# Roots of a layer norm moved in ScalarE's order, four tiles' rows given to VectorE, and a product stage over four PSUM banks instead of two

### What does this kernel compute?

```python
x = x + L1_gnn(layernorm(x))          # third block

def L1_gnn(x):
    h = x @ W_in + b_in
    for l in range(3):
        agg = segment_sum(h[src], dst, n) / deg
        h = relu(agg @ W_agg[l] + h @ W_self[l] + b_hid[l])
    return h @ W_out + b_out
```

### What does the change do?

ScalarE takes the second part's root right after it has copied tile 7 out and ahead of the eviction of chunk 1, and the third part's root ahead of tile 12's copy instead of tile 20's; the loads of W_agg, which stand beside that root, move with it. GpSimd normalises tiles 0 to 15 instead of 0 to 19, VectorE 16 to 24 instead of 20 to 24, and VectorE takes the third part's deviation after tile 19. The Z products go round banks 0 to 3 instead of 0 and 1, and the waits on the count of Z_lo are set for four.

```diff
+SHARED, ROOT_AT = 16, 12
...
-                for n in range(part.start, part.stop):
+                for n in range(part.start, min(part.stop, SHARED)):
...
-                    pe.wait_ge(z_ev, l * T + free(t, t))
+                    pe.wait_ge(z_ev, l * T + (t + 1))
                     for k in range(2):
-                        last = mm(bank[t % 2][0:P, 0:D], tile_cols(k, t), Wagg[...], start=k == 0, stop=k == 1)
+                        last = mm(bank[t % 4][0:P, 0:D], tile_cols(k, t), Wagg[...], start=k == 0, stop=k == 1)
                     last.then_inc(z_mm, 1)
-                pe.wait_ge(z_ev, l * T + (T + 2))
+                pe.wait_ge(z_ev, l * T + (T + 4))
...
             for n in range(T):
-                if n == PARTS[1].start:
-                    root_of(PARTS[1], 5)
-                if n == PARTS[2].start:
+                if n == ROOT_AT:
                     root_of(PARTS[2], 6)
                     act.wait_ge(pre_acc, sums_upto(4 * BLOCKS))
                     act.wait_ge(pre_st, 64 * KEPT)
                     for l in range(3):
                         act.dma_start(Wagg[:, l, :, :], ...)
                 copy_n(n)
+                if n == PARTS[0].stop - 1:
+                    root_of(PARTS[1], 5)
                 for g in chunks_behind(n):
                     chunk_in(g)
...
-                    fn(Z_hi[:, t, :], bank[t % 2][0:P, 0:D], ACT.Copy).then_inc(z_hi, 1)
+                    fn(Z_hi[:, t, :], bank[t % 4][0:P, 0:D], ACT.Copy).then_inc(z_hi, 1)
...
-            deviation(PARTS[2], 6)
             N2 = NORM[2]
-            for n in range(PARTS[2].start, T):
+            for n in range(SHARED, T):
+                if n == PARTS[2].start:
+                    deviation(PARTS[2], 6)
                 dve.wait_ge(N2["xn"], n)
...
-            dve.sem_inc(z_ev, 2)
+            dve.sem_inc(z_ev, 4)
...
-                    tt(Z_lo[:, t, :], bank[t % 2][0:P, 0:D], Z_hi[:, t, :].bitcast(FP32), ALU.subtract).then_inc(z_ev, 1)
+                    tt(Z_lo[:, t, :], bank[t % 4][0:P, 0:D], Z_hi[:, t, :].bitcast(FP32), ALU.subtract).then_inc(z_ev, 1)
```

More of the change, by code:

```diff
@@ L1227, in _ @@
                 for t in range(T):
-                    pe.wait_ge(z_ev, l * T + free(t, t))
+                    pe.wait_ge(z_ev, l * T + (t + 1))
                     for k in range(2):
-                        last = mm(bank[t % 2][0:P, 0:D], tile_cols(k, t), Wagg[:, bass.ds(l, 1), k, :].rearrange("p o n -> p (o n)"), start=k == 0, stop=k == 1)
+                        last = mm(bank[t % 4][0:P, 0:D], tile_cols(k, t), Wagg[:, bass.ds(l, 1), k, :].rearrange("p o n -> p (o n)"), start=k == 0, stop=k == 1)
                     last.then_inc(z_mm, 1)
-                pe.wait_ge(z_ev, l * T + (T + 2))
+                pe.wait_ge(z_ev, l * T + (T + 4))
                 pe.wait_ge(ld_wself, l * 16 + 16)
```

### Where does the old version spend its time?

The page is one execution under the profiler, slowest core; times in us unless marked ns, Lnnn a source line. Parts: engine busy times, 40 slices in busy tenths (PEclk is TensorE's granted clock), DMA queues, the critical chain, the costliest instruction groups (busy, mean ns, idle before and its releaser), DMA issues.

```text
span 2613.9 us, 35345 instructions
## 1 busy us (share of the span) xinstructions
PE 2212.2 (85%) x11583; PEld 1708.0 (65%) x11583; DVE 1500.0 (57%) x3256; ACT 1170.4 (45%) x2677; POOL 831.8 (32%) x760
## 2 busy tenths in 40 slices
PE   3521287898998979999999978998998999989997
PEld 2421276887887865444445645886886887878886
DVE  8888576887897955777775572222122224643322
ACT  4300243454444445767775334664664663422221
POOL 2002777777775767774000042000000001300000
PEclk9655688998999869999999989999999999989999
DMA  8940122212212254768763331441442343000001
GB/s 301 346 143 1 20 66 58 65 42 72 68 29 74 44 142 125 191 180 202 202 162 82 95 114 42 123 117 59 129 122 67 117 117 96 1 1 1 0 0 49
DMA packets 270435, 252.37 MB, mean 97 GB/s; under 512 B 128252, under 2 KB 250095, under 8 KB 269530
## 3 DMA queue, kind: packets, MB, share of 16 engines
q1 hardware_dynamic: 247565, 246.36, 32.3%
q0 software_dynamic: 21504, 0.22, 0.6%
q10 hardware_dynamic: 1242, 4.25, 0.6%
HBM read 169.52 MB, written 83.72 MB: 97 GB/s over the span
## 4 chain that ended last, share of the span: by engine, by line
PE 60%; DVE 4%; ACT 2%; issue 1%; DMA 0%; POOL 0%; SPq 0%; DVEq 0%; ACTq 0%
PE bank L1244 17%; PE bank L1108 7%; PE bank L1101 7%; PE bank L1333 7%; PE bank L1323 6%; PE bank L1230 3%; PE bank L1271 2%; PE bank L1156 2%; PE bank L1162 2%; PE bank L1039 1%; PE bank L1158 1%; PE bank L1202 1%; DVE am L2208 1%; PE bank L1026 1%; PE bank L1281 1%
## 5 line engine op out<-in xcount | busy, mean ns | idle before, releaser
L836 POOL DMA_INDIRECT cells<-val,idx x672 | 740.4, 1102 | 438.1 <-DVEq L2117 202.2
L2208 DVE SCALAR_TENSOR_TENSOR am<-row,below_s,RA 128x500 fp32r<-128x500 f32 (+1 forms) x700 | 435.7, 674 | 53.8 <-PE bank L1039 53.3
L1039 PE MATMUL bank<-V,am 128*125 128x260 f32 x2500 | 389.2, 297 | 64.5 <-DVE am L2208 63.6
L1692 ACT ACTIVATE turn<-piece 128x458 fp32r<-128x458 f16 x525 | 306.8, 587 | 213.7 <-PE bank L1244 190.1
L1244 PE MATMUL bank<-turn,Z_hi 125*128 125x458 f32 x1050 | 395.7, 377 | 5.8 <-issue 5.8
L1039 PEld LDWEIGHTS bank<-V,am 128*125 128x125 f32 x2500 | 333.6, 191 | 99.8 <-DVE am L2208 94.3
L1244 PE MATMUL bank<-turn,Z_lo 125*128 125x458 f32 x1050 | 390.7, 372 | 0.0
L1604 ACT ACTIVATE side<-row,plus_s 128x500 f16<-128x500 f32 (+1 forms) x448 | 257.9, 656 | 5.8 <-DVE am L2405 5.7
L885 POOL TENSOR_TENSOR XT_lo<-xT_s,XT_hi 128x250 fp32r<-128x250 f32 x25 | 17.0, 681 | 663.3 <-ACT xT_s L1720 663.3
L2686 DVE SCALAR_TENSOR_TENSOR RA<-bank,gates,RA 125x256 f32 (+1 forms) x200 | 96.7, 483 | 228.1 <-PE bank L1333 212.5
L2573 DVE TENSOR_TENSOR scaled<-bank,RD 128x458 f32<-128x458 f32 x42 | 24.7, 629 | 350.1 <-PE bank L1244 350.1
(11 more groups left out here) (446 smaller groups left out, 3017.0 us busy)
## 6 DMA issues: line engine op xcount, KB each, us to landing
piece<-cells_t SPq DMA_DIRECT2D x105, 572.5 KB, 3.8
cells<-VR SPq DMA_DIRECT2D x25, 896.0 KB, 16.8
cells<-zeros SPq DMA_DIRECT2D x25, 896.0 KB, 31.2
cells_t<-strip SPq DMA_DIRECT2D x50, 400.0 KB, 4.5
RA<-cells SPq DMA_DIRECT2D x30, 625.0 KB
ring<-cells SPq DMA_DIRECT2D x30, 625.0 KB
cells<-val,idx POOLq DMA_INDIRECT x672
y_d<-ystage SPq DMA_DIRECT2D x38, 224.0 KB
```

The lines of the kernel that those rows point to most:

```text
L836: pool.indirect_dma_start(out=cells, out_offset=bass.IndirectOffsetOnAxis(ap=at, axis=0), in_=number, in_offset=None).then_inc(done, 16)
L1039: last = mm(bank[4 + d][0:P, 0:260], am[:, k % NY, d * P:(d + 1) * P], V[:, s, m % HEADS, :], start=i == 0, stop=i == T - 1)
L1692: fn(turn32[:, t % KQ, :], piece[t // KQ][:, t % KQ, :], ACT.Copy).then_inc(t32_rdy, 1)
L2208: stt(am[:, y % NY, 0:n], row1[:, m % 3, 0:n], below_s[:, s, h:h + 1], slot_of(c, s)[:, 0:n], ALU.is_ge, ALU.mult).then_inc(am_rdy, 1)
```

### How long did it take before?

| what | value |
|---|---|
| time, median of 3 | 2617.53 us (2616.66 to 2619.04) |
| the profiled execution's own time | 2615.66 us |
| its span in the profile | 2613.9 us |
| mean granted TensorE clock | 0.919 |
| PE busy | 2212.2 us (85%) |
| DVE busy | 1500.0 us (57%) |
| ACT busy | 1170.4 us (45%) |
| POOL busy | 831.8 us (32%) |
| PE L1230 (the Z products) on the chain that ended last | 3% of the span |
| PE L1244 (the aggregation) on that chain | 17% of the span |

### What did the forecast say?

The prediction put both changed stages on the path to the end, with the aggregation behind bound by TensorE. Layer norm 7, first Z stage 3.5 and the other two 2 x 6 sum to 22.5 us: 2595 us, between 2589 and 2605.

### Did it help?

Faster: a run takes 1.0% less time than it did.

| | before | after |
|---|---|---|
| median | 2617.7 us (4 runs, 2616.66 to 2619.04) | 2590.73 us (4 runs, 2588.71 to 2592.78) |
| ratio, 95% interval | | 0.9897 (0.988 to 0.9914) |
| the profiled execution's own time, its span | 2615.66 us, 2613.9 us | 2591.45 us, 2589.7 us |
| first transpose of the stage to first Z matmul | 56.7 us | 49.5 us |
| Z stages of the three layers | 29.2, 33.9, 32.4 us | 25.5, 26.1, 26.8 us |

The kernel is 27.0 us faster (by the interval, 22.5 to 31.4 us). The last three lines of the table are differences of start times in the two traces. A Z stage is counted from its first Z matmul to the first aggregation matmul, an aggregation from there to the first matmul of the next stage.

A forecast was written before the change was run, and what follows sets the result against it.

The forecast's parts named there:

- The path: Layer norm and Z stages both stand on the path to the end; nothing behind should take the 22.5 us back.
- TensorE's pace in the Z products: Z products: with four banks a tile needs 0.86 us instead of 1.03; ScalarE and VectorE, about 0.4 us a tile, keep up.
- The first layer: First layer's Z products: begins at a low granted clock and gains some 20 x 0.17 = 3.5 us.
- The second and the third layer: Z products: four tiles ready instead of two when the 3.89 us wait ends; 5.7 us, perhaps 6.3, gained in each.
- The second root: Layer norm: second part's root, taken right away after a 1.3 us table load, and GpSimd's tile 8 about 4.5 us sooner.
- The third root: Layer norm: root at tile 12, with the moved tiles, removes VectorE's 13.76 us idling and TensorE's 2.92 us wait; ScalarE doesn't stall.
- The four tiles on VectorE: Layer norm: tiles 16 to 19 on VectorE, together with the third root, should remove TensorE's 2.92 us wait.

### Why was the prediction right, and where its sizes were off?

The main cause of the 27.0 us is the number of banks of the Z products: with the four banks alone, and the layer norm stage as before, the kernel took 2600.24 us against 2617.8 (ratio 0.993, interval 0.9911 to 0.995), and the three Z stages were 16.7 us shorter. With the layer norm stage alone changed it took 2611.59 us (ratio 0.9974).

- **The path.** The prediction said that both stages stand on the path to the end and that nothing behind takes the gain back. It holds in the main: the aggregation took 170.8 us in the first and the second layer before and after, and each part alone made the kernel faster by about what its stages lost. The third layer's aggregation took 172.2 us instead of 170.6, which the prediction had at nothing; the product behind it, faster by 1.7 us, made up for that.
- **TensorE's pace in the Z products.** It was to go from 1.03 us a tile to 0.86. With four banks 21 tiles took 18.39 us at a granted clock of 1.00, 0.88 each; with three banks 22 tiles took 19.26 us at 1.00, 0.88 each. So two banks limited the pace, and a third already ends that.
- **The first layer.** 3.5 us were predicted; 29.2 us became 25.5, which is 3.7. The granted clock over the stage's first 3 us was 0.53 before and 0.61 after.
- **The second and the third layer.** 5.7 us each, perhaps 6.3, from two tiles more at the start and a faster pace. The third gave 5.7, in part by luck: the low clock behind its wait went as well, but its first sixteen matmuls now ran in a low stretch (5.33 us at 0.74, where the second layer had 3.71 us at 1.00). The second gave 7.7: this is the term that was mis-sized. Two tiles (2.1 us) and the pace (3.6 us) make 5.7; the other 2 us are clock. Before, TensorE idled 3.89 us for Z_lo while ScalarE waited for the pieces' load, and then ran at a granted clock of 0.52 for 6.1 us. With four banks it idled 2.10 us and went on at 1.00. Whether the low clock comes with the wait was tried by taking the wait away at two banks: with ScalarE's widening put behind its Z copies, that stretch was at 1.00 under a load of 317 GB/s, and the second stage took 27.8 us instead of 33.9, which is the wait of 3.9 us and 2.2 us more: in this layer the low clock went with the wait.
- **The second root.** 4.5 us were predicted for taking it right away behind a table load of 1.3 us. Tile 8 came 4.8 us sooner in the stage, and so it did in a kernel that had only this root moved. The way there was another: the table load was over before the variance came, so the root itself was taken 6.0 us sooner, and 1.2 us of that were lost again because VectorE took the reciprocal only behind four other operations (1.66 us). The product of the second chunk of columns also fell into less of the low clock (4.85 us at 0.67 instead of 5.78 us at 0.56).
- **The third root.** The prediction counted nearly the whole wait of 2.92 us that TensorE had ahead of the third part. It gave 1.4 us. The wait went, but a wait of 1.20 us for ScalarE's copy stands in its place, and the root and the issues of the W_agg loads cost 0.5 us where they now stand, ahead of tile 12. The stage lost 7.15 us against 7 predicted, because the second root gave 0.3 us more and the product of the second chunk was 0.9 us shorter. That is luck in the sum, not a right step.
- **The four tiles on VectorE.** The prediction named them together with the third root. With GpSimd's share put back to 20 tiles and all else changed, the stage took 49.4 us against 49.5: the tiles brought nothing that shows.
- **The clock in the aggregation.** The granted clock was 1.00 in the aggregation of the first two layers before and after, and in the third it was 1.00 before and 0.92 after over the first chunk (22.5 us) and 1.00 behind it, which cost 1.6 us. What lowered it there isn't shown: with two banks and only ScalarE's widening moved, the three aggregations took 3.8 us more than before, and with two banks and only the second root moved 2.1 us more.

The sum by stages is 7.15 + 3.7 + 7.7 + 5.7 = 24.2 us, just the difference of the two profiled spans (2613.9 and 2589.7 us); outside these stages 0.45 us saved ahead of them and 1.7 us saved in the output product of the graph network cancel against 1.6 us lost in the third aggregation and 0.6 us lost behind the output product. The prediction had 22.5 us for the same sum, with 12 us for the second and the third layer together, which gave 13.4. The medians differ by 27.0 us; the 2.8 us between are the distance of the profiled executions from their medians (before 2.0 us below it, after 0.7 us above), and lie inside the interval of 22.5 to 31.4 us.

### What carries over to other kernels?

When several engines hand a bank round, compare the length of the round (here 2.06 us from one matmul group to the next in the same bank) with the number of banks times TensorE's own time for a tile (0.86 us): two banks are too few here (1.72 us), three are enough for the pace (2.58 us), and the fourth paid only where the consumer starts late and TensorE can fill banks ahead (Z stages of 25.4, 27.7 and 29.1 us with three banks, 25.5, 26.1 and 26.8 us with four). TensorE took 1.03 us a tile at two banks and 0.88 at three and at four. Look as well at what stands ahead of the evictions in their engine's program: with two banks, ScalarE's widening behind its copies instead of ahead of them brought 9.1 us by the medians. Both together, four banks and the later widening, were not run. Count a wait of TensorE twice, once for its length and once for the clock at which it comes out (here 3.89 us, and 0.52 over the 6.1 us behind it), and count a removed wait only down to the next one that stands behind it (here 2.92 us, with 1.20 us in its place).

### What did the runs show of the hardware that was not expected?

- The granted clock behind TensorE's wait for Z_lo in the second and third layer: 0.52 and 0.79 behind 3.89 us and 3.71 us (before), 0.51 and 0.50 behind 3.28 and 3.66 us (layer norm changed alone), 0.50 and 0.52 behind 4.04 and 4.32 us (only the second root moved), 1.00 and 0.62 behind 2.37 and 3.43 us (three banks), 1.00 and 1.00 behind 2.10 and 1.10 us (the whole change), 1.18 and 0.91 us (four banks alone) and 2.63 and 2.29 us (the whole change with GpSimd's share as before). With two banks the last 92 matmuls of a stage took 26.1 us at the first of these clocks and 24.8 us (1999.38 to 2024.2 us) at the second.
- The clock at the start of these stages, behind 2.52 us without work in every trace, differed for the same kernel: with the whole change the first sixteen matmuls took 3.71 us in the second layer and 5.33 us in the third. It differed at the start of the aggregations too, which took 170.6 to 172.4 us over all these kernels. What decides it stays open.
- Behind many short waits the clock was not low: with two banks in the steady state TensorE's weight loads waited 0.20 and 0.41 us for Z_lo by turns, one wait for each tile, and the granted clock was 1.00 (1801 to 1822.9 us of the trace before).
- GpSimd's normalisation of a tile took about 2.1 us while VectorE ran its twelve operations RA<-ylate,gates,RA (1544.15 to 1549.40 us of the trace after) and 1.2 us for the next tile, while VectorE ran RA<-ystage,gates,RA on the same tensor: TensorE's transposes behind GpSimd started at 1545.62, 1547.74, 1549.85 and 1551.06 us. So the longer time doesn't stand beside every operation of VectorE on that tensor; whether the first form causes it, and by which property, stays open.
